# Stacking the first batch's queries and keys in parts, and moving three weight splits

## The edit

Batch 0 alone is stacked in parts. VectorE stacks the first quarter of the query heads of both token tiles and the first half of the key heads in the prologue; GpSimd stacks quarter 1, then splits the next x, then stacks the second half of the keys and quarters 2 and 3. Tile 1's rotated queries are kept apart in the `Oat` tile, so both tiles can be held at once. The prologue turns only quarter 0 of the queries and half 0 of the keys; the rest is turned in steps 0 to 5 of batch 0. `split_late(0)` moves to step 4 of batch 0, `split_late(1)` to step 12, and `split_late(2)` to step 4 of batch 1; the load of the third x is issued earlier on the queue. In layer 1's feed-forward GpSimd waits for `normed` before its later bias adds. Core of the diff:

```diff
+            def stack_some_queries(t, r, s, k):
+                hs, c = slice(8 * k, 8 * k + 8), 2 * k + t
+                wait(eng, q_parts, t + 1)
+                eng.tensor_tensor(Qs[t][:, hs, :, :][:, :, 0], r[:, hs].unsqueeze(2).to_broadcast([P, 8, 2, HD]),
+                                  s[:, hs].unsqueeze(2).to_broadcast([P, 8, 2, HD]), ALU.add).then_inc(part_hi, 1)
+                wait(eng, part_hi, c + 1)
+                eng.tensor_tensor(r[:, hs], r[:, hs], s[:, hs], ALU.add).then_inc(part_rot, 1)
+                wait(eng, part_rot, c + 1)
+                return eng.tensor_tensor(Qs[t][:, hs, :, :][:, :, 1], r[:, hs].unsqueeze(2).to_broadcast([P, 8, 2, HD]),
+                                         Qs[t][:, hs, :, :][:, :, 0].bitcast(F32), ALU.subtract)
...
@@ SyncE
             for i, (src, n) in enumerate(((w_o, D), (w_base, D))):
                 sp.wait_ge(w_lo, KT + i)
                 sp.dma_start(raw[:, :, 0:n], src).then_inc(raw_in, 16)
+            sp.wait_ge(xs_lo, 2)
+            sp.dma_start(xT32[:], xT_in[:, 2]).then_inc(xt_in, 16)
             sp.wait_ge(w_lo, KT + 2)
             sp.dma_start(raw[:, 0, 0:D], w_lb).then_inc(raw_in, 16)
...
-            sp.wait_ge(xs_lo, 2)
-            sp.dma_start(xT32[:], xT_in[:, 2]).then_inc(xt_in, 16)
             sp.wait_ge(w_lo, KT + 3)
             for t, src in later:
                 sp.dma_start(t, src).then_inc(later_in, 16)
@@ TensorE, batch
+                    if first and i < 6:
+                        for k, t in (((1, 0), (1, 1)), (), ((2, 0),), ((2, 1),), ((3, 0),), ((3, 1),))[i]:
+                            turn_queries(b, k, t)
+                        if i == 1:
+                            turn_keys(b, 1, 0)
@@ TensorE, prologue
                 queries(n, 1, 0)
+                queries(n, 1, 1)
                 turn_queries(n, 0, 0)
                 turn_keys(n, 0, 0)
-                queries(n, 1, 1)
-                turn_queries(n, 1, 0)
                 turn_keys(n, 0, 1)
                 turn_queries(n, 0, 1)
-                turn_queries(n, 1, 1)
-                turn_queries(n, 2, 0)
-                turn_queries(n, 2, 1)
-                turn_queries(n, 3, 0)
@@ ScalarE and GpSimd, batch
-                    if i == 6:
-                        if first:
-                            split_late(0)
-                    if i == 9:
-                        if first:
-                            split_late(1)
...
+                    if i == 4 and first:
+                        split_late(0)
+                    if i == 12 and first:
+                        split_late(1)
+                    if i == 4 and second:
+                        split_late(2)
@@ VectorE, prologue
                 rotate_queries(n, 0)
+                stack_some_queries(0, rq, tq, 0).then_inc(first_q, 1)
                 rotate_keys(n)
-                stack_keys(n)
+                stack_some_keys(0, some_k_hi, some_k_rot).then_inc(first_k, 1)
                 rotate_queries(n, 1)
-                stack_queries(n, 1)
+                stack_some_queries(1, *rotated(0, 1), 0).then_inc(first_q, 1)
@@ GpSimd, prologue
-                stack_queries(n, 0)
+                wait(pool, first_q, 2)
+                for t in range(TT):
+                    stack_some_queries(t, *rotated(0, t), 1).then_inc(more_q, 1)
                 split_next(n)
+                stack_some_keys(1, k_hi, k_rot).then_inc(k_lo, 1)
+                for k in (2, 3):
+                    for t in range(TT):
+                        stack_some_queries(t, *rotated(0, t), k).then_inc(more_q, 1)
+                wait(pool, more_q, 6)
+                pool.memset(gate[:, 3:4], 0.0).then_inc(q_hi, 2)
+                pool.memset(gate[:, 4:5], 0.0).then_inc(q_rot, 2)
+                pool.memset(gate[:, 5:6], 0.0).then_inc(q_lo, 2)
@@ layer 1 feed-forward, GpSimd
             add_b2(0)
             rescale(0)
+            pool.wait_ge(normed, CT)
             add_b2(1)
```

More of the change, by code:

```diff
@@ L69, in layer0 @@
         V = sb("V", [P, TT, G, VC])
-        gate = sb("gate", [P, 3])
+        gate = sb("gate", [P, 6])
         p, nmax = sb("p", [P, 2, 2, 3 * P]), sb("nmax", [P, 2, 4])
@@ L83, in layer0 @@
         QI = {kt: i for i, kt in enumerate(QB)}
+        FIRST_QB, FIRST_KB = {(0, 0): F2, (0, 1): 1, (1, 0): F2, (1, 1): OB}, {(0, 0): OB, (0, 1): TB}
         dve_zeroed, consts_in, xt_in, x_in, raw_in, zeroed = (
@@ L108, in layer0 @@
         kv1_hi, kv1_lo, q1_hi, q1_lo = sem("kv1_hi"), sem("kv1_lo"), sem("q1_hi"), sem("q1_lo")
+        some_k_hi, some_k_rot, part_hi, part_rot, first_q, first_k, more_q = sem("some_k_hi"), sem("some_k_rot"), sem("part_hi"), sem("part_rot"), sem("first_q"), sem("first_k"), sem("more_q")
         gate_passed, variance_gate, sorting_gate = sem("gate_passed"), sem("variance_gate"), sem("sorting_gate")
@@ L122, in tok, with is_first, q_bank, turn_bank @@
             return slice(t * P, (t + 1) * P)
+        def is_first(n):
+            return isinstance(n, int) and n == 0
+        def q_bank(n, t):
+            return 3 if is_first(n) and t == 1 else (F0, F1)[t]
+        def turn_bank(n, k, t):
+            return FIRST_QB.get((k, t), F2) if is_first(n) else QB[k, t]
+        def rotated(n, t):
+            return (Oat[:, 0], Oat[:, 1]) if is_first(n) and t == 1 else (rq, tq)
+        def key_bank(n, k, t):
+            return FIRST_KB.get((k, t), KB[k, t]) if is_first(n) else KB[k, t]
+        def turn_index(n, k, t):
+            return 2 * k + t if is_first(n) else 8 * n + QI[k, t]
         def kt_view(ap):
@@ L138, in stack_queries, with stack_some_keys @@
                                    ALU.subtract).then_inc(q_lo, 1)
+            def stack_some_queries(t, r, s, k):
[8 more added lines that the diff above has]
+                                         Qs[t][:, hs, :, :][:, :, 0].bitcast(F32), ALU.subtract)
+            def stack_some_keys(k, hi, rot):
+                gs = slice(4 * k, 4 * k + 4)
+                wait(eng, k_parts, 1)
+                for t in range(TT):
+                    eng.tensor_tensor(Ks[t][:, gs, :, 0], rk[:, t, gs].unsqueeze(2).to_broadcast([P, 4, 4, HD]),
+                                      tk[:, t, gs].unsqueeze(2).to_broadcast([P, 4, 4, HD]), ALU.add).then_inc(hi, 1)
+                wait(eng, hi, 2)
+                eng.tensor_tensor(rk[:, :, gs], rk[:, :, gs], tk[:, :, gs], ALU.add).then_inc(rot, 1)
+                wait(eng, rot, 1)
+                for t in range(TT):
+                    ins = eng.tensor_tensor(Ks[t][:, gs, :, 1], rk[:, t, gs].unsqueeze(2).to_broadcast([P, 4, 4, HD]),
+                                            Ks[t][:, gs, :, 0].bitcast(F32), ALU.subtract)
+                return ins
             def stack_keys(n):
@@ L153, in stack_keys @@
                 ins.then_inc(k_lo, 1)
-            return stack_queries, stack_keys
+            return stack_queries, stack_keys, stack_some_queries, stack_some_keys
         @block.sync
@@ L218, in queries @@
                     wait(pe, xs_lo, n + 1)
-                    wait(pe, qt_done, 8 * n - 1)
-                elif part == 0:
+                    if isinstance(n, int) and n == 1:
+                        wait(pe, q_parts, 1)
+                    else:
+                        wait(pe, qt_done, 8 * n - 1)
+                elif part == 0 and not is_first(n):
                     wait(pe, k_parts, n + 1)
@@ L225, in queries @@
                         wait(pe, w_lo, kt + 1)
-                    mm = product(pe, bank[:, (F0, F1)[t], :], halves(xT, slice(None), kt, tok(t)),
+                    mm = product(pe, bank[:, q_bank(n, t), :], halves(xT, slice(None), kt, tok(t)),
                                  halves(Wqkv, slice(None), kt, slice(0, QW)), kt == 0, kt == KT - 1)
@@ L241, in turn_queries @@
             def turn_queries(n, k, t):
-                wait(pe, q_lo, 2 * n + 1 + t)
-                if (k, t) == (0, 0):
+                if not is_first(n):
+                    wait(pe, q_lo, 2 * n + 1 + t)
+                elif k == 0:
+                    wait(pe, first_q, t + 1)
+                else:
+                    wait(pe, more_q, 2 * k + t - 1)
+                if is_first(n):
+                    if (k, t) == (1, 0):
+                        wait(pe, qt_done, 1)
+                    elif (k, t) == (1, 1):
+                        wait(pe, k_set, 1)
+                    elif (k, t) == (2, 0):
+                        wait(pe, k_set, 3)
+                    elif k > 1:
+                        wait(pe, qt_done, 2 * k + t)
+                elif (k, t) == (0, 0):
+                    if isinstance(n, int) and n == 1:
+                        wait(pe, qt_done, 8)
                     wait(pe, added, 4 * n - 7)
@@ L264, in turn_queries @@
                     i = 4 * k + j
-                    mm = pe.transpose(bank[:, QB[k, t], tok(j)].bitcast(F32R),
+                    mm = pe.transpose(bank[:, turn_bank(n, k, t), tok(j)].bitcast(F32R),
```

(56 more changed lines are left out.)

## The program it belongs to

```python
xq = apply_rotary_emb((x @ Wq).reshape(b, s, 32, 16))
xk = jnp.repeat(apply_rotary_emb((x @ Wk).reshape(b, s, 8, 16)), 4, axis=2)
xv = jnp.repeat((x @ Wv).reshape(b, s, 8, 16), 4, axis=2)
scores = jnp.einsum('bqhd,bkhd->bhqk', xq, xk) / math.sqrt(16)
probs = softmax(where(causal, scores, -inf))
out = einsum('bhqk,bkhd->bqhd', probs, xv).reshape(b, s, 512) @ Wo
# layer 0: x = LN(x + out); x = LN(x + lora_mixture_ffn(x))
# layer 1: x = LN(x + attention(x)); x = LN(x + gelu_ffn(x))
```

## Baseline

| | before |
|---|---|
| time, median of 3 runs (lowest to highest) | 2238.28 us (2234.84 to 2238.34) |
| time of the profiled execution, and its span | 2234.42 us, 2232.6 us |
| TensorE matmul busy | 2133.5 us (96%) |
| VectorE, ScalarE, GpSimd busy | 1513.9, 1094.5, 796.4 us |

### Its profile

The page is one execution under the profiler, slowest core; times in us unless marked ns, Lnnn a source line. Parts: engine busy times, 40 slices in busy tenths (PEclk is TensorE's granted clock), DMA queues, the critical chain, the costliest instruction groups (busy, mean ns, idle before and its releaser), DMA issues. The chain is left out here.

```text
span 2232.6 us, 44997 instructions
## 1 busy us (share of the span) xinstructions
PE 2133.5 (96%) x14656; PEld 1872.2 (84%) x14656; DVE 1513.9 (68%) x4831; ACT 1094.5 (49%) x2782; POOL 796.4 (36%) x623
## 2 busy tenths in 40 slices
PE   5799999988799999999999999999999998999998
PEld 4577777767699999999999999999999986888886
DVE  5466666665677777777778777777777886333336
ACT  4887788784444444445434445344444443222222
POOL 1554434423433434434434335334344335101011
PEclk7899999999899999999999999999999999999999
DMA  2100111121700000000000000001000000000002
GB/s 90 58 22 29 47 47 47 38 76 39 297 0 19 30 0 19 28 0 19 28 0 19 28 0 19 28 0 47 0 0 19 0 0 29 25 23 28 19 19 75
DMA packets 19833, 73.05 MB, mean 33 GB/s; under 512 B 2625, under 2 KB 3137, under 8 KB 17601
## 3 DMA queue, kind: packets, MB, share of 16 engines
q1 hardware_dynamic: 19776, 72.36, 9.0%
HBM read 55.57 MB, written 16.78 MB: 32 GB/s over the span
## 5 line engine op out<-in xcount | busy, mean ns | idle before, releaser
L1484 ACT ACTIVATE a_q_hi<-kept_rows 128x512 fp32r<-128x512 f32 x128 | 81.2, 634 | 401.8 <-POOL kept_rows L1289 399.7
L1470 ACT ACTIVATE kept_rows<-kept_rows,a_nmax 128x128 f32<-128x128 f32 (+1 forms) x512 | 227.0, 444 | 64.5 <-DVE a_nmax L1557 63.6
L26 PE MATMUL bank<-a_XT_hi,kept_Wq_lo 128*128 (+1 forms) x896 | 250.3, 279 | 0.0
L25 PE MATMUL bank<-a_XT_lo,kept_Wq_hi 128*128 (+1 forms) x896 | 250.1, 279 | 0.0
L24 PE MATMUL bank<-a_XT_hi,kept_Wq_hi 128*128 (+1 forms) x896 | 250.1, 279 | 0.0
L859 DVE CUSTOM_DVE_ANT_0 l_p<-bank,kept_mask 128x256 f32<-128x256 f32 (+1 forms) x512 | 152.1, 353 | 140.9 <-issue 86.3
L1289 POOL TENSOR_TENSOR kept_rows<-kept_rows,a_tmp 128x512 f32<-128x512 f32 x127 | 164.3, 1294 | 190.4 <-DVE a_tmp L1577 190.4
L24 PE MATMUL bank<-a_Wo_hi,a_o_hi 128*128 128x512 f32 x512 | 205.6, 402 | 1.1 <-DVE a_o_lo L1535 1.1
L1679 POOL TENSOR_TENSOR a_k<-a_k,a_tmp 128x256 f32<-128x256 f32 x64 | 47.1, 736 | 441.1 <-DVE a_tmp L1577 441.1
L26 PE MATMUL bank<-a_Wo_hi,a_o_lo 128*128 128x512 f32 x512 | 200.1, 391 | 0.0
L25 PE MATMUL bank<-a_Wo_lo,a_o_hi 128*128 128x512 f32 x512 | 199.3, 389 | 0.0
(11 more groups left out here) (273 smaller groups left out, 6572.4 us busy)
## 6 DMA issues: line engine op xcount, KB each, us to landing
kept_stage<-w_attn SPq DMA_DIRECT2D x7, 1536.0 KB, 6.1
kept_stage<-w_attn SPq DMA_DIRECT2D x8, 1024.0 KB, 4.8
kept_raw<-w_ffn SPq DMA_DIRECT2D x8, 513.0 KB, 3.5
kept_rows<-xT SPq DMA_DIRECT2D x8, 512.0 KB, 5.5
l_X<-x SPq DMA_DIRECT2D x8, 512.0 KB, 3.8
x<-l_X SPq DMA_DIRECT2D x16, 256.0 KB, 2.0
x2T_hi<-kept_stage SPq DMA_DIRECT2D x8, 512.0 KB, 4.2
x2T_lo<-kept_stage SPq DMA_DIRECT2D x8, 512.0 KB, 5.0
```

What stands on the lines that cost most here:

```text
L25: pe.matmul(out, w[0], x[1], start=False, stop=False)
L26: return pe.matmul(out, w[1], x[0], start=False, stop=last)
L1470: act.activation(t, t, ACT.Exp, bias=nmax[:, j:j + 1], scale=-1.0, accum_out=rsum[:, j:j + 1]).then_inc(exp_done, 1)
```

## Forecast, written ahead of the run

TensorE is busy 96% of the span but not yet saturated at the start, where GpSimd's stacking chain sets the pace. Earlier stacking 14 us plus spread splits 4.5 us save 18.5 us, giving 2220 us, range 2213 to 2229.

## On the chip

Faster: a run takes 0.87% less time than it did.

| | before | after |
|---|---|---|
| time, median of 4 runs (lowest to highest) | 2236.56 us (2234.48 to 2238.34) | 2216.92 us (2216.48 to 2217.51) |
| ratio, 95% interval | | 0.9913 (0.9895 to 0.993) |
| span of the profiled execution | 2232.6 us | 2214.6 us |
| TensorE matmul busy | 2133.5 us | 2133.1 us |

A forecast was written before the change was run, and what follows sets the result against it.

The forecast's parts named there:

- First scores at about 24 us, 15 us earlier: Start of batch 0: with only quarters stacked first, the first scores start at about 24 us, 15 us earlier.
- The early start was worth 14 us at GpSimd's stacking for batch 1: Batch 0: GpSimd starts stacking batch 1's first queries at about 41 us in place of 55.13, 14 us earlier.
- After that stacking the pace is set by it: Middle of batch 0: GpSimd's stacking chain, on which batch 1's keys also hang, sets the pace; no separate size.
- The splits were worth 4.5 us: Late splits: loads land before they are wanted, so ScalarE's waits of 3.05 and 1.53 us go, about 4.5 us.
- Nothing further on matters: Later program, layer 1 included: taken as saturated, with no term in the sum of 18.5 us.
- Nothing is given back: Later program: the gain of 18.5 us is kept to the end, as layer 1 is saturated.
- The way to a slower end: Last split in batch 1 delays later x loads, 2 us in six batches; half the gain lost: 2243 us, chance 0.05.

## Looking back

### Why the time came out as forecast, and the sum did not

The time was forecast at 2220 us (2213 to 2229) and came out at 2216.92. That the total came so near is luck: one term of the sum was 6.0 us too large, another of 7.6 us was left out, and the two cancelled.

The main cause: the gain comes from three separate places, and the largest single piece is one line. Against one set of runs of the kernel before (2235.22 us), the wait that holds back GpSimd's later bias adds in layer 1's feed-forward gives 7.96 us by itself (2227.26 us). The changed kernel without that wait gains 10.41 us (2224.81 us), and the changed kernel with the late weight splits and the load of the third x at their old places gains 13.43 us (2221.79 us). So stacking batch 0 by parts gives 13.43 - 7.96, about 5.5 us, and moving the splits and that load 10.41 - 5.47, about 4.9 us. The three add up to 18.4 us, and the whole change stands 18.3 us below the same median. By the trace the stacking by parts is worth more, 7.5 us at the end of layer 1's attention in the profiled execution with the splits at their old places; that execution was the fastest of its four (2219.36 us against the median of 2221.79).

In what follows, the lead is how much earlier a point of the program is reached than in the kernel before.

- **First scores at about 24 us, 15 us earlier: right.** They start at 22.79 us after and at 39.16 before, 16.4 us earlier.
- **The early start was worth 14 us at GpSimd's stacking for batch 1: wrong, it was 8.0.** The forecast reasoned that GpSimd would end batch 0's stacking at about 39 us and start batch 1's at about 41, once VectorE had rotated its queries. It did end at 39.8 us (each quarter took 2.0 us where 1.8 were reckoned, but it began early enough), and the rotation at 41.4. But the stacking writes again the tiles from which TensorE turns batch 0's queries, and it waits for all eight turns; the last now stands in step 5 and ran at 46.44 us, so the stacking started at 47.15. The forecast counted the rotation as the last wait and left this older one out; the change moves the turn that ends it from step 0 to step 5. With the last two turns put into step 3, the stacking started at 43.16 us and the kernel took 2213.36 us.
- **After that stacking the pace is set by it: borne out in the main.** With the splits at their old places the lead is 7.9 us both there and at batch 1. With the splits moved the lead grows between the two, by 4.8 us in the changed kernel (from 8.0) and by 4.9 with the last two turns in step 3 (from 12.0), but also by 6.0 and 6.9 in single executions of two kernels with the changed kernel's code at this place. So the stacking is not the only thing that sets it. The start of batch 1 lay between 89.05 and 90.80 us in the three executions of that code, and at 86.68 with the turns in step 3.
- **The splits were worth 4.5 us: right in size, about 4.9, and in part by another way.** The forecast added two waits of ScalarE for loads, 3.05 and 1.53 us. With the splits put back into the changed kernel these waits were 1.47 and 1.67 us, 3.1 together, and batch 1 came 4.9 us later. The split of `w_base` also held GpSimd: its second stacking for batch 1 came at 75.51 us in place of 67.55. No run puts back one engine's splits without the other's.
- **Nothing further on matters: wrong.** This is the term that was put at nothing. The forecast left the wait in the feed-forward out of its sum because layer 1 is busy throughout by the shares. One 10 us stretch there had TensorE busy for 4.11 us only. The chain of waits of the kernel before runs through it: normalising, low part of h, sum of rows, low part of x, and TensorE behind them. VectorE was slowed on it by GpSimd's twelve adds: 5.80 us for what takes 1.92 alone. With those adds left out and no wait the four normalising operations took 1.92 us and the kernel 2215.45 us, so it is the adds and not the order.
- **Nothing is given back: not shown either way.** In the profiled execution 1.8 us of the lead were lost between batch 7 and layer 1 (below), and 0.6 in layer 1. But the kernel before with nothing but the wait added lost 1.2 and 1.3 us in the same places, where its code is that of the kernel before; amounts of this size are what one execution differs from another by.
- **The way to a slower end did not happen:** moving the last split into batch 1 held up no load that mattered. The lead is 12.8 us at batch 1 and still 12.8 at batch 7 (475.7 us before, 462.9 after). None of the turns put between batch 0's first steps has a wait of TensorE in front of it. The price of that end, 2243 us, is 2241 by the terms that were named for it (2238.28 + 6 x 2 - 18.5 / 2); the rest had no working.

So the forecast had 14 + 4.5 = 18.5 us, and the trace has 8.0 + 4.8 - 1.8 - 0.6 + 7.6 = 18.0, each term of one execution.

The Trainium skill, in "SBUF — State Buffer", section "Who interferes with whom", says that VectorE contends with GpSimd when it has two inputs in SBUF and GpSimd reads SBUF, or when it runs in a mode that takes both ports, as `tensor_scalar` can; with one SBUF input outside those modes it does not. The trace agrees: two SBUF inputs went from 1.29 to 3.43 us and the `tensor_scalar` from 1.92 to 5.80, while adds with one input in a bank stayed at 2.47 and 2.48. The Trainium skill says there too that the port is held for a whole instruction; no run here shows that.

### What to carry to other kernels

When work is made to start earlier, follow each buffer that it writes again to its last reader: a reader that the change moves later can take part of the gain back, as it took 4 us here, and its wait can be in code that the diff doesn't show. When GpSimd and VectorE both work on tiles in SBUF, see which of the two is on the chain that TensorE waits for, and hold the other back; here one wait in front of adds with time to spare gave 8.0 us, more than the rearranged stacking of the first batch (5.5 us by the medians, 7.5 in one trace). A busy share over a stage hides such a place, and short stretches or the engine's own waits show it.

### What was not expected of the hardware

TensorE's granted clock fell in batch 7 in the profiled execution of the changed kernel and not in that of the kernel before, at the same point of the program. Stretches of 7 us from the start of that batch, before:

```profile
475.00:482.00 7.00, 3.84 (x43) 2.83 (x42) 3.40 (x20) 6.19 (x15) 0.00 (x0) 1.00 0.75 246
482.00:489.00 7.00, 6.92 (x67) 4.97 (x59) 3.39 (x21) 6.61 (x18) 0.00 (x0) 1.00 0.68 281
```

and after:

```profile
462.00:469.00 7.00, 4.92 (x36) 3.70 (x38) 3.10 (x22) 6.19 (x16) 0.00 (x0) 0.76 0.67 228
469.00:476.00 7.00, 6.83 (x52) 4.91 (x48) 3.96 (x22) 5.51 (x15) 0.00 (x0) 0.75 0.83 300
```

TensorE has little to do in the first of the two stretches in both (3.84 and 4.92 us of 7), but only after does the clock go between its two levels (2.4 and 1.2 GHz): the shares 0.76 and 0.75 are means of the two. The lead fell from 12.8 us at the start of batch 7 to 11.0 at the start of layer 1. In the changed kernel without the wait, without wait and adds, and with the turns in step 3, shares below 0.85 stood at the same point too, and 3.0, 1.9 and 2.9 us of the lead went; with the splits at their old places the clock stayed at 1.00 and nothing went. The kernel before with only the wait added also kept 1.00 there, yet lost 1.2 us up to layer 1, with a share of 0.92 against 1.00 between 500 and 520 us. These are single executions; why the clock falls in one and not in another is left open.
